# Decoder layer with routed experts on one core: the expert tiles' four steps in another order, their expert numbers loaded ahead

## The chip, the cores and the metric

One core of one Trainium2 chip. The metric is the device time of one execution in microseconds, smaller is better. The kernel before was timed three times: 1101.00, 1101.93 and 1102.92 us, median 1101.93 us.

## What is computed

A decoder layer over 16 sequences of 128 tokens with 256 features (2048 tokens): latent attention with 32 heads, a WKV recurrence against the context, and a mixture of experts with a shared expert. Only the last part bears on the change:

```python
router_logits = x @ Wr                                   # 8 experts
probs = jax.nn.softmax(router_logits, axis=-1)
routing_weights, selected = jax.lax.top_k(probs, 2)
C = einsum('tk,tke->te', routing_weights, one_hot(selected, 8))
expert_out = vmap(lambda wg, wu, wd: (silu(x @ wg) * (x @ wu)) @ wd)(Wg, Wu, Wd)   # 256 -> 176 -> 256
moe_out = einsum('te,eth->th', C, expert_out)
out = moe_out + sigmoid(x @ Wsg) * shared
```

## The kernel before

The program is written by hand for each engine, one instruction stream per engine, tied by semaphores. Its stages follow each other: attention, WKV and routing in waves, the shared expert, then the **expert tiles**, then the combination of each token's two expert rows, and the output.

The routing sorts the 4096 (token, choice) rows by expert into tiles of 128 rows, in a DRAM tensor `hs_d`. There are NT = 39 tiles; a table `tabi` on the chip tells for tile i which block of `hs_d` holds it (row 0) and whose expert weights it needs (row 1). A tile takes this path, where j is its number:

- SP (line 570) loads tile j's 128 rows of 258 numbers into slot `j % RING` of `rows`, with RING = 6. Before that it waits on `y_out` of this slot (line 569): tile j-6 must have been written out.
- PE **rT** (line 1794): two 128x128 transposes. ACT **hTh** (line 1381) copies them out rounded, DVE **hTl** (line 1166) makes the rest that the rounding left. DVE `row_at` (line 1164) makes the addresses of the tile's outputs.
- PE **gu** (line 1388, `ps<-eg`): six matmuls of 352 columns against the expert's gate and up weights; the weights' address comes from a register. ACT **gated** (1377), DVE **acts** (1160).
- PE **aT** (line 1770): two transposes. ACT **ah** (1372), DVE **al** (1154).
- PE **dn** (line 1388, `ps<-ed`): six matmuls of 256 columns against the down weights. ACT **yrow** (1366) scales the result.
- POOL (line 741) scatters `yrow` to DRAM `ys_d` by an indirect DMA, which increments `y_out` when it has landed.

The steps of several tiles are interleaved by rounds. In round i, PE goes through dn of tile i-3, aT of tile i-2, gu of tile i-1, rT of tile i, in this order, the latest step first; ACT and DVE likewise. `hTh`, `hTl`, `gated`, `acts`, `ah` and `al` have two buffers each, and the PSUM banks of rT, gu and aT one each, so that rT of tile i also waits for hTl of tile i-1 and gu of tile i-1 for acts of tile i-2. PE gets the expert numbers in registers by loads from `tabi`, eight at a time (AT_ONCE = 8), in line 1776, ahead of gu of tiles 0, 8, 16, 24 and 32.

Of the kernel before, what the change touches and what calls it, by code (L numbers as in the profile page):

```python
# [17 lines left out]
ALU = mybir.AluOpType  # L18
ACT = mybir.ActivationFunctionType
AX = mybir.AxisListType  # L20

B, S, D = 16, 128, 256
TOK = B * S
KT = D // 128
# [10 lines left out]
E, TOPK, FE, FS = 8, 2, 176, 704  # L35
# [55 lines left out]
NT = TOK * TOPK // 128 + E - 1  # L91
HT = TOK * E // 128
RING = 6
# [5 lines left out]
AT_ONCE = 8  # L99
# [50 lines left out]
def decoder_program(nc, xT_d, ctx_d, td_d, tf_d, qaw_d, qaln_d, kvw_d, kvln_d, head_d, wr_d,  # L150
                    wgu_d, wd_d, rope_d, mask_d, ident_d, low_d, sel_d, out_d):
    stack = ExitStack()
    with stack:
# [8 lines left out]
        ident = sb(stack, "ident", [128, 128])  # L162
# [35 lines left out]
        tabi = sb(stack, "tabi", [128, 2, NT], I32)  # L198

        after = ExitStack()  # L200
        rows = sb(after, "rows", [128, RING, RW])
        hTh = sb(after, "hTh", [128, 2, D], F32R)
        hTl = sb(after, "hTl", [128, 2, D], F32R)
        gated = sb(after, "gated", [128, 2, FE])
        acts = sb(after, "acts", [128, 2, 256])
        ah = sb(after, "ah", [128, 2, 256], F32R)
        al = sb(after, "al", [128, 2, 256], F32R)
        yrow = sb(after, "yrow", [128, YR, D])
        spare_i = sb(after, "spare_i", [128, NT], I32)
        spare = sb(after, "spare", [128, NT])  # L210
        row_at = sb(after, "row_at", [128, RING], I32)
# [22 lines left out]
        p = sb(att, "p", [128, 2, HG, S])  # L234
# [38 lines left out]
        eg = sb(ffn, "eg", [128, E, 2, KT, 2 * FE], F32R)  # L273
# [33 lines left out]
        rows_in = [sem(f"rows_in{i}") for i in range(RING)]  # L307
# [54 lines left out]
        EGU_BANK, EAT_BANK, EY_BANK, ET_BANK = 0, 1, 2, 7  # L362

        def bank(i):
            return ps[:, i, :]
# [4 lines left out]
        def f32(ap):  # L370
            return ap.bitcast(F32)
# [31 lines left out]
        def now(eng, s, value):  # L403

            if not (isinstance(value, int) and value <= 0):
                eng.wait_ge(s, value)
# [341 lines left out]
        def _(dve):  # L748
# [342 lines left out]
            for n in range(NQ):  # L1091
                c, k = n // BQ, n % BQ
# [55 lines left out]


            for i in range(NT + 2):  # L1150
                if 0 <= i - 2:
                    j = i - 2
                    dve.wait_ge(ah_set, j + 1)
                    dve.tensor_tensor(al[:, j % 2, :], bank(EAT_BANK)[:, 0:256], f32(ah[:, j % 2, :]), ALU.subtract
                                      ).then_inc(al_set, 1)
                if 0 <= i - 1 < NT:
                    j = i - 1
                    dve.wait_ge(gated_set, j + 1)
                    now(dve, aT_done, j - 1)
                    dve.tensor_tensor(acts[:, j % 2, 0:FE], gated[:, j % 2, :], bank(EGU_BANK)[:, FE:2 * FE], ALU.mult  # L1160
                                      ).then_inc(acts_set, 1)
                if i < NT:
                    dve.wait_ge(hTh_set, i + 1)
                    dve.tensor_tensor(row_at[:, i % RING:i % RING + 1], rows[:, i % RING, D:D + 1], spare[:, i:i + 1],
                                      ALU.min)
                    dve.tensor_tensor(hTl[:, i % 2, :], bank(ET_BANK)[:, 0:D], f32(hTh[:, i % 2, :]), ALU.subtract
                                      ).then_inc(hTl_set, 1)
            for c in range(NCH):
                for m in range(KT):
                    dve.wait_ge(comb_done, c + 1)  # L1170
# [6 lines left out]
        def _(act):  # L1177
# [129 lines left out]
            for n in range(NQ):  # L1307
                c, k = n // BQ, n % BQ
# [49 lines left out]


            for i in range(NT + 3):  # L1360
                if 0 <= i - 3:
                    j = i - 3
                    act.wait_ge(dn_done, j + 1)
                    if j >= YR:
                        act.wait_ge(y_out[(j - YR) % RING], 16 * ((j - YR) // RING + 1))
                    act.activation(yrow[:, j % YR, :], bank(EY_BANK + j % 2)[:, 0:D], ACT.Copy,  # L1366
                                   scale=rows[:, j % RING, D + 1:]).then_inc(yrow_set, 1)
                if 0 <= i - 2 < NT:
                    j = i - 2
                    act.wait_ge(aT_done, j + 1)  # L1370
                    now(act, dn_done, j - 1)
                    act.activation(ah[:, j % 2, :], bank(EAT_BANK)[:, 0:256], ACT.Copy).then_inc(ah_set, 1)
                if 0 <= i - 1 < NT:
                    j = i - 1
                    act.wait_ge(gu_done, j + 1)
                    now(act, acts_set, j - 1)
                    act.activation(gated[:, j % 2, :], bank(EGU_BANK)[:, 0:FE], ACT.Silu).then_inc(gated_set, 1)
                if i < NT:
                    act.wait_ge(rT_done, i + 1)
                    now(act, gu_done, i - 1)  # L1380
                    act.activation(hTh[:, i % 2, :], bank(ET_BANK)[:, 0:D], ACT.Copy).then_inc(hTh_set, 1)

# [1 line left out]
        def _(pe):  # L1386
            def mm(out, lhsT, rhs, start, stop, **kw):
                return pe.matmul(out, lhsT, rhs, start=start, stop=stop, **kw)  # L1388
# [151 lines left out]
            for u in range(NCH + 2):  # L1540
# [11 lines left out]
                if u >= 2:  # L1552
# [3 lines left out]
                    for b in range(BC):  # L1556
                        last = pe.transpose(bank(RQ_BANK)[:, b * KVLR:(b + 1) * KVLR], ckn[:, b * S:(b + 1) * S],
                                            ident[0:KVLR, 0:KVLR])
# [101 lines left out]
            for n in range(NQ):  # L1660
                c, k = n // BQ, n % BQ
# [87 lines left out]
            pe.wait_ge(hrow_set, NW)  # L1749
            pe.wait_ge(z_added, KT * NCH)  # L1750
            expert = {}
            for i in range(NT + 3):
                if 0 <= i - 3:
                    j = i - 3
                    pe.wait_ge(al_set, j + 1)
                    now(pe, yrow_set, j - 1)
                    for k in range(2):
                        rows_h, rows_l = (a[:, j % 2, 128 * k:128 * (k + 1)] for a in (ah, al))
                        wh, wl = (ed[:, bass.ds(expert[j], 1), n, k, :].rearrange("p a n -> p (a n)") for n in range(2))
                        out = bank(EY_BANK + j % 2)[:, 0:D]  # L1760
                        mm(out, rows_h, wh, k == 0, False)
                        mm(out, rows_h, wl, False, False)
                        last = mm(out, rows_l, wh, False, k == 1)
                    last.then_inc(dn_done, 1)
                if 0 <= i - 2 < NT:
                    j = i - 2
                    pe.wait_ge(acts_set, j + 1)
                    now(pe, al_set, j)
                    for k in range(2):
                        last = pe.transpose(bank(EAT_BANK)[:, 128 * k:128 * (k + 1)],  # L1770
                                            acts[:, j % 2, 128 * k:128 * (k + 1)], ident[:, :])
                    last.then_inc(aT_done, 1)
                if 0 <= i - 1 < NT:
                    j = i - 1
                    if j % AT_ONCE == 0:
                        _, values = nc.values_load_multi_w_load_instructions(
                            tabi[0:1, 1, j:min(j + AT_ONCE, NT)], engines=[mybir.EngineType.PE], min_val=0, max_val=E - 1,
                            skip_runtime_bounds_check_because="a sum over experts of which at most one is taken")
                        expert.update(enumerate(values, j))
                    pe.wait_ge(hTl_set, j + 1)  # L1780
                    now(pe, acts_set, j)
                    for k in range(KT):
                        toks_h, toks_l = (a[:, j % 2, 128 * k:128 * (k + 1)] for a in (hTh, hTl))
                        wh, wl = (eg[:, bass.ds(expert[j], 1), n, k, :].rearrange("p a n -> p (a n)") for n in range(2))
                        out = bank(EGU_BANK)[:, 0:2 * FE]
                        mm(out, toks_h, wh, k == 0, False)
                        mm(out, toks_h, wl, False, False)
                        last = mm(out, toks_l, wh, False, k == KT - 1)
                    last.then_inc(gu_done, 1)
                if i < NT:  # L1790
                    pe.wait_ge(rows_in[i % RING], 16 * (i // RING + 1))
                    now(pe, hTl_set, i)
                    for k in range(KT):
                        last = pe.transpose(bank(ET_BANK)[:, 128 * k:128 * (k + 1)],  # L1794
                                            rows[:, i % RING, 128 * k:128 * (k + 1)], ident[:, :])
                    last.then_inc(rT_done, 1)
            for c in range(NCH):
                pe.wait_ge(ys_in[c], 16 * TOPK)
                now(pe, comb_added, KT * (c - 1))
                for m in range(KT):  # L1800
                    for b in range(BC):
                        for k in range(TOPK):
                            last = mm(bank(4 + 2 * (c % 2) + m)[:, b * S:(b + 1) * S],
                                      ysr[:, c, k, b, 128 * m:128 * (m + 1)], ident[:, :], k == 0, k == TOPK - 1)
# [73 lines left out]
```

## Time and profile before

| | |
|---|---|
| median of 3 runs | 1101.93 us (1101.00 to 1102.92) |
| the profiled execution's own time | 1098.72 us |
| its span | 1096.9 us |
| first transpose of the expert tiles | 950.09 us from the span's start |
| end of the last yrow | 1066.88 us |
| PE / DVE / ACT / POOL busy in the span | 88 / 62 / 45 / 52% |

All times below are microseconds from the start of the span. Durations come from this one execution. It is 3.21 us shorter than the median of the runs.

### The profile page before, as it was taken

The page shows a single profiled execution, that of the slowest core. Times are in us where ns is not written, and L with a number is a line of the kernel's source. Part 1 is how long each engine was busy: PE and PEld are TensorE (multiplying, and loading weights), DVE is VectorE, ACT ScalarE, POOL GpSimd, SP SyncE. Part 2 cuts the span into 40 slices and gives each one's busy share as a digit, 9 for nine tenths or more (in the row PEclk, how much of TensorE's full clock was granted, in tenths as well). Part 3 has the DMA queues.
Part 4 walks back from the last instruction along what each step waited for, and adds up shares of the span by engine and source line. Part 5 has one row for each costly group of instructions (what it writes and reads, how often), then busy time and mean ns, then how long its engine had stood idle before and what let it go on. Part 6 is the DMA issues. An engine that isn't in the chain of part 4 may idle for free.

```text
span 1096.9 us, 17486 instructions
## 1 busy us (share of the span) xinstructions
PE 961.7 (88%) x5345; PEld 724.9 (66%) x5345; DVE 680.1 (62%) x1381; ACT 495.0 (45%) x1689; POOL 574.1 (52%) x541
## 2 busy tenths in 40 slices
PE   6999799999979889979889989888768789799975
PEld 3657577777657657657667667666546567588865
DVE  1255666666697797687697688787255762244431
ACT  1212256555545555545455555556345333244440
POOL 1111555555566676666675767666376664133330
PEclk9987799999999999999999999999888899899998
DMA  9994175565434334424423633421121121023326
GB/s 284 253 249 150 39 215 189 158 228 169 128 84 131 106 90 137 112 77 119 137 80 97 187 96 99 133 77 49 45 55 50 56 64 53 0 83 95 91 82 231
DMA packets 79354, 130.97 MB, mean 119 GB/s; under 512 B 10624, under 2 KB 47936, under 8 KB 79264
## 3 DMA queue, kind: packets, MB, share of 16 engines
q1 hardware_dynamic: 62800, 82.76, 27.6%
q0 software_dynamic: 16464, 47.10, 14.0%
q8 instruction: 46, 0.75, 0.3%
q14 instruction: 44, 0.36, 0.1%
HBM read 71.98 MB, written 41.06 MB: 103 GB/s over the span
## 4 chain that ended last, share of the span: by engine, by line
PE 46%; POOL 18%; issue 16%; DVE 13%; DMA 4%; ACT 2%; SPq 1%; POOLq 0%; DVEq 0%; ACTq 0%
PE ps L1388 41%; POOL qa L631 6%; POOL p L636 4%; DMA qs<-qt 3%; PE ps L1506 2%; POOL hs L681 2%; DVE qt L835 2%; PE ps L1770 1%; DVE nmax L841 1%; DVE ps L1075 1%; PE ps L1794 1%; POOL wo L703 1%; DVE qa L832 1%; POOL v L664 1%; POOL g L661 1%
## 5 line engine op out<-in xcount | busy, mean ns | idle before, releaser
L636 POOL TENSOR_TENSOR p<-p,pinv 128x512 f32<-128x512 f32 x128 | 133.0, 1039 | 198.3 <-DVE pinv L848 198.1
L1237 ACT ACTIVATE p<-ps,nmax 128x128 f32<-128x128 f32 x512 | 180.8, 367 | 111.1 <-DVE nmax L841 108.3
L631 POOL TENSOR_TENSOR qa<-qa,qs 128x512 f32<-128x512 f32 x128 | 163.5, 1277 | 42.3 <-DMA qs<-qt 42.0
L1388 PEld LDWEIGHTS ps<-ka,qa 128*128 128x128 f32 x1024 | 139.3, 197 | 3.6
L1388 PE MATMUL ps<-ka,qa 128*128 128x128 f32 x1024 | 137.6, 279 | 0.0
L1251 ACT ACTIVATE oTh<-ps 128x256 fp32r<-128x256 f32 x128 | 49.0, 383 | 184.5 <-PE ps L1388 184.5
L1506 PE MATMUL ps<-ident,p 128*128 128x128 f32 x512 | 82.9, 285 | 53.3 <-POOL p L636 53.0
L832 DVE TENSOR_TENSOR qa<-ps,rope 128x512 f32<-128x512 f32 x128 | 87.0, 679 | 62.7 <-PE ps L1388 61.6
L1388 PE MATMUL ps<-qn1h,mw 128*128 128x512 f32 x256 | 116.3, 454 | 4.5 <-DVE qt L835 3.0
L1506 PEld LDWEIGHTS ps<-ident,p 128*128 128x128 f32 x512 | 58.1, 142 | 93.7 <-POOL p L636 76.7
L1237 ACT ACTIVATION_READ_ACCUMULATOR p<-ps,nmax 128x1 f32 x512 | 105.1, 205 | 0.0
L1388 PE MATMUL ps<-oTh,wo 128*128 128x512 f32 x256 | 98.9, 428 | 0.9 <-DVE oTl L853 0.9
L841 DVE TENSOR_REDUCE nmax<-ps 128x4 f32<-128x512 f32 x128 | 88.5, 691 | 6.1 <-PE ps L1388 2.3
L835 DVE TENSOR_TENSOR qt<-ps,rope 64x512 f32<-64x512 f32 x128 | 88.9, 694 | 4.5 <-DMA qs<-qt 0.5
L1388 PE MATMUL ps<-pT,ckv 128*64 128x256 f32 x512 | 84.1, 407 | 2.2 <-ACT pT L1244 2.0
L1244 ACT ACTIVATE pT<-ps 128x512 f32<-128x512 f32 x128 | 77.7, 607 | 17.3 <-PE ps L1506 16.8
L1388 PE MATMUL ps<-qn,mw 128*128 128x512 f32 x256 | 84.1, 411 | 0.0
L741 POOL DMA_INDIRECT ys<-yrow,row_at x39 | 38.0, 975 | 85.2 <-ACT yrow L1366 85.2
L1388 PEld LDWEIGHTS ps<-oTh,wo 128*128 128x128 f32 x256 | 49.2, 192 | 34.7 <-issue 23.9
L853 DVE TENSOR_TENSOR oTl<-ps,oTh 128x256 fp32r<-128x256 f32 x128 | 54.3, 424 | 28.0 <-ACT oTh L1251 24.7
L1388 PEld LDWEIGHTS ps<-qn1h,mw 128*128 128x128 f32 x256 | 50.9, 199 | 15.1 <-issue 8.2
L1388 PEld LDWEIGHTS ps<-qn,mw 128*128 128x128 f32 x256 | 50.9, 199 | 12.1
(230 smaller groups left out, 1994.2 us busy)
## 6 DMA issues: line engine op xcount, KB each, us to landing
mw<-mws POOLq DMA_DIRECT2D x24, 1024.0 KB, 5.5
hs<-hrow SPq DMA_DIRECT2D x64, 258.0 KB, 9.0
qs<-qt SPq DMA_DIRECT2D x256, 64.0 KB, 2.0
wo<-wos POOLq DMA_DIRECT2D x24, 512.0 KB, 4.1
mws<-mw SPq DMA_DIRECT2D x8, 1024.0 KB, 8.2
raw_m<-in_head SPq DMA_DIRECT2D x8, 896.0 KB, 6.3
raw_v<-in_head SPq DMA_DIRECT2D x8, 640.0 KB, 6.4
rows<-hs SPq DMA_DIRECT2D x39, 129.0 KB, 2.1
```

The source lines that it names most:

```text
L631: pool.tensor_tensor(query, query, qs[:, job % 2, :], ALU.subtract).then_inc(q_set, 1)
L636: pool.tensor_tensor(p[:, n % 2, :, :], p[:, n % 2, :, :], pinv[:, n % 2, :].unsqueeze(2).to_broadcast([128, HG, S]), ALU.mult).then_inc(s ...
L741: pool.indirect_dma_start(ys_d, bass.IndirectOffsetOnAxis(row_at[:, i % RING:i % RING + 1], 0), yrow[:, i % YR, :], None, bounds_check=TOP ...
L832: dve.tensor_tensor(by_b(qa[:, par, job % HG, :]), by_b(query_bank(job)), over_b(rope[:, 0, :]), ALU.mult).then_inc(qcos_set, 1)
L835: dve.tensor_tensor(by_b(qt[KVLR:, job % 2, :]), by_b(query_bank(job)[KVLR:, :]), over_b(rope[KVLR:, 1, :]), ALU.mult).then_inc(qt_set, 1)
L841: dve.tensor_reduce(nmax[:, n % 2, :], bank(S_BANK + n % 2).rearrange("p (h k) -> p h k", h=HG), AX.X, ALU.max, negate=True).then_inc(max_ ...
L853: dve.tensor_tensor(oTl[:, par, :, b * S:b * S + S], bank(PV_BANK)[:, 0:NP * S].rearrange("p (a s) -> p a s", a=NP), f32(oTh[:, par, :, b ...
L1237: last = act.activation(p[:, n % 2, hd, :], bank(S_BANK + n % 2)[:, hd * S:hd * S + S], ACT.Exp, bias=nmax[:, n % 2, hd:hd + 1], accum_out ...
L1244: act.activation(pT[:, n % 2, :, :].rearrange("p h q -> p (h q)"), bank(PT_BANK), ACT.Copy).then_inc(pT_set, 1)
L1251: act.activation(oTh[:, par, :, b * S:b * S + S], bank(PV_BANK)[:, 0:NP * S].rearrange("p (a s) -> p a s", a=NP), ACT.Copy).then_inc(oTh_s ...
L1388: return pe.matmul(out, lhsT, rhs, start=start, stop=stop, **kw)
L1506: last = pe.transpose(bank(PT_BANK)[:, j * S:(j + 1) * S], p[:, n % 2, j, :], ident[:, :])
```

## The change

The four steps of a round go in the order of a tile's path, on PE, ACT and DVE: rT of tile i, gu of tile i-1, aT of tile i-2, dn of tile i-3, each still a round apart. In gu and dn the third of each three matmuls is now the one with the low part of the weights. DVE makes `row_at` behind hTl. The loads of all 39 expert numbers stand before the first round.

```diff
 # DVE
             for i in range(NT + 2):
-                if 0 <= i - 2:
-                    j = i - 2
-                    dve.wait_ge(ah_set, j + 1)
-                    dve.tensor_tensor(al[:, j % 2, :], bank(EAT_BANK)[:, 0:256], f32(ah[:, j % 2, :]), ALU.subtract
-                                      ).then_inc(al_set, 1)
+                if i < NT:
+                    dve.wait_ge(hTh_set, i + 1)
+                    dve.tensor_tensor(hTl[:, i % 2, :], bank(ET_BANK)[:, 0:D], f32(hTh[:, i % 2, :]), ALU.subtract
+                                      ).then_inc(hTl_set, 1)
+                    dve.tensor_tensor(row_at[:, i % RING:i % RING + 1], rows[:, i % RING, D:D + 1], spare[:, i:i + 1],
+                                      ALU.min)
                 if 0 <= i - 1 < NT:
...
-                if i < NT:
...
+                if 0 <= i - 2:
...
 # ACT
             for i in range(NT + 3):
+                if i < NT:
...
+                    act.activation(hTh[:, i % 2, :], bank(ET_BANK)[:, 0:D], ACT.Copy).then_inc(hTh_set, 1)
+                if 0 <= i - 1 < NT:
...
+                    act.activation(gated[:, j % 2, :], bank(EGU_BANK)[:, 0:FE], ACT.Silu).then_inc(gated_set, 1)
+                if 0 <= i - 2 < NT:
...
+                    act.activation(ah[:, j % 2, :], bank(EAT_BANK)[:, 0:256], ACT.Copy).then_inc(ah_set, 1)
                 if 0 <= i - 3:
...
-                if 0 <= i - 2 < NT:
...
-                if 0 <= i - 1 < NT:
...
-                if i < NT:
...
 # PE
             pe.wait_ge(z_added, KT * NCH)
             expert = {}
+            for j in range(0, NT, AT_ONCE):
+                _, values = nc.values_load_multi_w_load_instructions(
+                    tabi[0:1, 1, j:min(j + AT_ONCE, NT)], engines=[mybir.EngineType.PE], min_val=0, max_val=E - 1,
+                    skip_runtime_bounds_check_because="a sum over experts of which at most one is taken")
+                expert.update(enumerate(values, j))
             for i in range(NT + 3):
+                if i < NT:
+                    pe.wait_ge(rows_in[i % RING], 16 * (i // RING + 1))
+                    now(pe, hTl_set, i)
...
+                    last.then_inc(rT_done, 1)
+                if 0 <= i - 1 < NT:
+                    j = i - 1
+                    pe.wait_ge(hTl_set, j + 1)
+                    now(pe, acts_set, j)
...
+                        mm(out, toks_h, wh, k == 0, False)
+                        mm(out, toks_l, wh, False, False)
+                        last = mm(out, toks_h, wl, False, k == KT - 1)
+                    last.then_inc(gu_done, 1)
+                if 0 <= i - 2 < NT:
...
+                    last.then_inc(aT_done, 1)
                 if 0 <= i - 3:
                     j = i - 3
                     pe.wait_ge(al_set, j + 1)
...
                         mm(out, rows_h, wh, k == 0, False)
-                        mm(out, rows_h, wl, False, False)
-                        last = mm(out, rows_l, wh, False, k == 1)
+                        mm(out, rows_l, wh, False, False)
+                        last = mm(out, rows_h, wl, False, k == 1)
                     last.then_inc(dn_done, 1)
-                if 0 <= i - 2 < NT:
...
-                if 0 <= i - 1 < NT:
-                    j = i - 1
-                    if j % AT_ONCE == 0:
...
-                if i < NT:
...
```

Each step keeps its own waits and its own semaphores.

PE at the start of the expert tiles, as a difference (- before, + changed). L1794 and L1762 are rT, L1776 and L1753 the loads of expert numbers.

```order
 L1388 MATMUL ps<-acth,wfl 128x512
-L1794 MATMUL ps<-ident,rows 128x128 [waits z_added,hrow_set,rows_in0,table_set,piece_l]
-L1794 MATMUL ps<-ident,rows 128x128
-L1776 TENSOR_LOAD tabi
+L1753 TENSOR_LOAD tabi [waits hrow_set,z_added,table_set,piece_l]
+L1753 TENSOR_LOAD tabi x4
+L1762 MATMUL ps<-ident,rows 128x128 [waits rows_in0]
+L1762 MATMUL ps<-ident,rows 128x128
+L1762 MATMUL ps<-ident,rows 128x128 [waits hTl_set,rows_in1]
```

All five loads now stand ahead of the first transpose, and behind the wait for z_added.

PE in a middle round before: from rT of tile 8 to gu of tile 8. `ps<-ed` is dn (here of tile 6), L1770 is aT (tile 7), `ps<-eg` is gu.

```order
L1794 MATMUL ps<-ident,rows 128x128 [waits hTl_set,rows_in2]
...
L1388 ISA [waits yrow_set,al_set]
L1388 MATMUL ps<-ed,ah 128x256
...
L1388 MATMUL ps<-ed,al 128x256
L1770 MATMUL ps<-ident,acts 128x128 [waits al_set,acts_set]
L1770 MATMUL ps<-ident,acts 128x128
L1776 TENSOR_LOAD tabi
L1388 ISA [waits acts_set,hTl_set]
L1388 MATMUL ps<-eg,hTh 128x352
```

What stood here is a whole round, with one of the four loads inside the loop. The same round of PE changed, from rT of tile 8 on. L1762 is rT, L1782 is aT.

```order
L1762 MATMUL ps<-ident,rows 128x128 [waits hTl_set,rows_in2]
L1762 MATMUL ps<-ident,rows 128x128
L1388 ISA [waits acts_set,hTl_set]
L1388 MATMUL ps<-eg,hTh 128x352
...
L1782 MATMUL ps<-ident,acts 128x128 [waits al_set,acts_set]
L1782 MATMUL ps<-ident,acts 128x128
L1388 ISA [waits yrow_set,al_set]
L1388 MATMUL ps<-ed,ah 128x256
L1388 MATMUL ps<-ed,al 128x256
```

Before, dn of tile j-2 followed rT of tile j at once, and gu closed the round. Changed, rT of tile j is followed by gu of tile j-1, aT of tile j-2 and dn of tile j-3: between rT of tile j+3 and dn of tile j there are a gu and an aT, and rT of tile j+3 takes the place that rT of tile j+2 had.

## Rows read from the trace of the kernel before

**Rows 1.** The chain that ended last: start us, us, what.

```profile
950.09 0.67 PE ps L1794 x2
...
975.18 1.91 issue
...
1063.93 0.45 PE ps L1770 x2
...
1066.40 0.48 ACT yrow L1366
```

**Rows 2.** Timeline of one round, all engines: start us, us, engine line op.

```profile
988.36 0.58 PE L1388 MATMUL ps<-eg,hTh 128*128 x2
...
989.43 0.38 PE L1794 MATMUL ps<-ident,rows 128*128 128x128 f32 x2
...
989.57 0.48 PE L1388 MATMUL ps<-ed,ah 128*128 x2
...
989.85 0.39 ACT L1381 ACTIVATE hTh<-ps 128x256 fp32r<-128x256 f32 x1
...
990.34 0.42 DVE L1166 TENSOR_TENSOR hTl<-ps,hTh 128x256 fp32r<-128x256 f32 x1
...
990.37 0.44 PE L1770 MATMUL ps<-ident,acts 128*128 128x128 f32 x2
990.56 0.47 ACT L1366 ACTIVATE yrow<-ps,rows 128x256 f32<-128x256 f32 x1 [0.33 <-PE ps L1388]
...
990.90 0.59 PE L1388 MATMUL ps<-eg,hTh 128*128 x2
```

**Rows 3.** Timeline of POOL: the scatters of tiles 0, 11, 12 and 32.

```profile
961.21 1.01 POOL L741 DMA_INDIRECT ys<-yrow,row_at  x1 [15.82 <-ACT yrow L1366]
...
991.81 0.97 POOL L741 DMA_INDIRECT ys<-yrow,row_at  x1 [1.55 <-ACT yrow L1366]
994.34 0.97 POOL L741 DMA_INDIRECT ys<-yrow,row_at  x1 [1.56 <-ACT yrow L1366]
...
1052.69 0.97 POOL L741 DMA_INDIRECT ys<-yrow,row_at  x1 [1.57 <-ACT yrow L1366]
```

**Rows 4.** Timeline of SP's queue: the row loads of tiles 6, 18 and 38.

```profile
963.83 0.34 SPq L570 DMA_DIRECT2D rows<-hs  x1
...
998.88 0.34 SPq L570 DMA_DIRECT2D rows<-hs  x1
...
1055.46 0.34 SPq L570 DMA_DIRECT2D rows<-hs  x1
```

**Rows 5.** DMA issues, 950 to 1070: median us to landing last.

```profile
rows<-hs SPq DMA_DIRECT2D x33, 129.0 KB, 2.1
```

**Rows 6.** The loads of expert numbers: min/median/max ns, first and last start.

```profile
L1776 PEldq TENSOR_LOAD <-tabi x5: 1980/2071/2123, 950.1 to 1044.4; - x5
```

**Rows 7.** Windows: us, busy of PE, PEld, DVE, ACT, POOL, then granted clock.

```profile
977.10:980.50 3.40, 3.40 (x14) 3.33 (x14) 0.76 (x3) 0.70 (x2) 0.06 (x1) 0.51 0.37 97
...
1044.80:1048.00 3.20, 1.39 (x10) 1.30 (x10) 0.45 (x2) 0.61 (x3) 0.97 (x1) 1.00 0.45 128
```

**Rows 8.** Timeline of PE around a rise of the clock, 956 to 963.

```profile
956.06 0.95 PE L1388 MATMUL ps<-eg,hTh 128*128 x2
...
957.98 0.63 PE L1794 MATMUL ps<-ident,rows 128*128 128x128 f32 x2
958.26 0.78 PE L1388 MATMUL ps<-ed,ah 128*128 x2
...
959.69 0.57 PE L1770 MATMUL ps<-ident,acts 128*128 128x128 f32 x2
...
961.08 0.38 PE L1794 MATMUL ps<-ident,rows 128*128 128x128 f32 x2
961.28 0.51 PE L1388 MATMUL ps<-ed,ah 128*128 x2
...
962.10 0.38 PE L1770 MATMUL ps<-ident,acts 128*128 128x128 f32 x2
```

More of the change, by code:

```diff
@@ L1161, in _ @@
                                       ).then_inc(acts_set, 1)
-                if i < NT:
[L1163 to L1167, printed above, removed]
+                if 0 <= i - 2:
+                    j = i - 2
+                    dve.wait_ge(ah_set, j + 1)
+                    dve.tensor_tensor(al[:, j % 2, :], bank(EAT_BANK)[:, 0:256], f32(ah[:, j % 2, :]), ALU.subtract
+                                      ).then_inc(al_set, 1)
             for c in range(NCH):
@@ L1360, in _ @@
             for i in range(NT + 3):
+                if i < NT:
+                    act.wait_ge(rT_done, i + 1)
+                    now(act, gu_done, i - 1)
+                    act.activation(hTh[:, i % 2, :], bank(ET_BANK)[:, 0:D], ACT.Copy).then_inc(hTh_set, 1)
+                if 0 <= i - 1 < NT:
+                    j = i - 1
+                    act.wait_ge(gu_done, j + 1)
+                    now(act, acts_set, j - 1)
+                    act.activation(gated[:, j % 2, :], bank(EGU_BANK)[:, 0:FE], ACT.Silu).then_inc(gated_set, 1)
+                if 0 <= i - 2 < NT:
+                    j = i - 2
+                    act.wait_ge(aT_done, j + 1)
+                    now(act, dn_done, j - 1)
+                    act.activation(ah[:, j % 2, :], bank(EAT_BANK)[:, 0:256], ACT.Copy).then_inc(ah_set, 1)
                 if 0 <= i - 3:
@@ L1367, in _ @@
                                    scale=rows[:, j % RING, D + 1:]).then_inc(yrow_set, 1)
-                if 0 <= i - 2 < NT:
[L1369 to L1372, printed above, removed]
-                if 0 <= i - 1 < NT:
-                    j = i - 1
-                    act.wait_ge(gu_done, j + 1)
-                    now(act, acts_set, j - 1)
-                    act.activation(gated[:, j % 2, :], bank(EGU_BANK)[:, 0:FE], ACT.Silu).then_inc(gated_set, 1)
-                if i < NT:
-                    act.wait_ge(rT_done, i + 1)
-                    now(act, gu_done, i - 1)
-                    act.activation(hTh[:, i % 2, :], bank(ET_BANK)[:, 0:D], ACT.Copy).then_inc(hTh_set, 1)
         @block.tensor
@@ L1751, in _ @@
             expert = {}
-            for i in range(NT + 3):
+            for j in range(0, NT, AT_ONCE):
[3 more added lines that the diff above has]
+                expert.update(enumerate(values, j))
+            for i in range(NT + 3):
+                if i < NT:
+                    pe.wait_ge(rows_in[i % RING], 16 * (i // RING + 1))
+                    now(pe, hTl_set, i)
+                    for k in range(KT):
+                        last = pe.transpose(bank(ET_BANK)[:, 128 * k:128 * (k + 1)],
+                                            rows[:, i % RING, 128 * k:128 * (k + 1)], ident[:, :])
+                    last.then_inc(rT_done, 1)
+                if 0 <= i - 1 < NT:
+                    j = i - 1
+                    pe.wait_ge(hTl_set, j + 1)
+                    now(pe, acts_set, j)
+                    for k in range(KT):
+                        toks_h, toks_l = (a[:, j % 2, 128 * k:128 * (k + 1)] for a in (hTh, hTl))
+                        wh, wl = (eg[:, bass.ds(expert[j], 1), n, k, :].rearrange("p a n -> p (a n)") for n in range(2))
+                        out = bank(EGU_BANK)[:, 0:2 * FE]
+                        mm(out, toks_h, wh, k == 0, False)
[3 more added lines that the diff above has]
+                if 0 <= i - 2 < NT:
+                    j = i - 2
+                    pe.wait_ge(acts_set, j + 1)
+                    now(pe, al_set, j)
+                    for k in range(2):
+                        last = pe.transpose(bank(EAT_BANK)[:, 128 * k:128 * (k + 1)],
+                                            acts[:, j % 2, 128 * k:128 * (k + 1)], ident[:, :])
+                    last.then_inc(aT_done, 1)
                 if 0 <= i - 3:
@@ L1761, in _ @@
                         mm(out, rows_h, wh, k == 0, False)
-                        mm(out, rows_h, wl, False, False)
-                        last = mm(out, rows_l, wh, False, k == 1)
+                        mm(out, rows_l, wh, False, False)
+                        last = mm(out, rows_h, wl, False, k == 1)
                     last.then_inc(dn_done, 1)
-                if 0 <= i - 2 < NT:
[L1766 to L1772, printed above, removed]
-                if 0 <= i - 1 < NT:
-                    j = i - 1
-                    if j % AT_ONCE == 0:
[L1776 to L1789, printed above, removed]
-                if i < NT:
[L1791 to L1796, printed above, removed]
             for c in range(NCH):
```

## The prediction

> **What bounds the kernel now.** The change touches only the expert tiles, so I read the profile for that stage alone. First the chain of waits: the stage runs from the first transpose at 950.09 to the end of the last yrow, 1066.40 + 0.48 = 1066.88 [rows 1], 116.8 us for 39 tiles. On the chain stand PE's matmuls and, ahead of tile 8 and of tiles 16, 24 and 32 in the same way, a gap of PE put down to "issue", 1.91 us [rows 1]. In it PE's sequencer loads the next eight expert numbers, 2.07 us in the median of the five loads [rows 6].
>
> Then the timeline of one round [rows 2]. gu starts at 988.36 and again at 990.90: a round is 2.54 us. PE looks full, but it is not what sets the round: gu waits for hTl of the same tile. Read the circle from the rows: gu 988.36, rT behind it 989.43, hTh 989.85, hTl 990.34 to 990.76, next gu 990.90. aT had started at 990.37 and a pair of transposes holds PE for about 0.2 us, so PE is idle for 0.3 us and released by hTl. This circle exists because rT stands right ahead of the gu that needs it, with only dn and aT between.
>
> Last, the circle through memory, which costs nothing now. Tile j+6 can be loaded only when tile j is out. yrow of tile 11 starts at 990.56, its scatter on POOL at 991.81: 1.25 us [rows 2, 3]. From the start of a scatter to SP's load of the tile six later: tile 0 at 961.21, tile 6 at 963.83, so 2.62; tile 12 at 994.34, tile 18 at 998.88, so 4.54; tile 32 at 1052.69, tile 38 at 1055.46, so 2.77 [rows 3, 4]. The 33 such distances have a mean of 3.10. The load lands after 2.1 [rows 5], and PE takes it about 0.1 later. From the start of yrow of tile j to the earliest rT of tile j+6 that makes 1.25 + 3.10 + 2.1 + 0.1 = 6.55 us. Before, yrow of tile j starts 1.13 behind rT of tile j+2 (989.43 to 990.56 [rows 2]), so a tile is back 7.7 us behind rT of tile j+2, and needed four rounds, 10.2 us, behind it: 2.5 us to spare.
>
> **The change, part by part.** *The circle through hTl goes.* In the new order rT of tile i is followed by gu, aT and dn of other tiles before anything needs hTl of tile i. What PE itself needs for a round at 2.4 GHz: gu 1.07 (988.36 to 989.43 [rows 2]), rT 0.20, dn 0.82 (961.08, 961.28, 962.10 [rows 8]), aT 0.21 like rT: 2.30 us. By that alone 39 rounds would gain 0.24 us each, 9 us.
>
> *The circle through memory gets longer, and closes.* dn of tile j moves from right behind rT of tile j+2 to behind rT of tile j+3, gu of tile j+2 and aT of tile j+1. So yrow of tile j starts 1.13 + 1.07 + 0.21 = 2.4 us behind rT of tile j+3, and rT of tile j+6 can't start before 2.4 + 6.55 = 8.95 us behind rT of tile j+3. Three rounds therefore last at least 8.95 us, 2.98 us each, where they lasted 7.6. The ring of six row slots, whose one tile more in flight was free before, is now what bounds. Late next behind it would be PE, 6.9 us of every 8.95.
>
> *The loads of expert numbers.* Four stalls inside the loop go, and with them the clock that fell behind some. The five loads now stand behind the wait for z_added and ahead of the first transpose, with nothing beside them: PE's queue is empty, ACT, DVE and POOL wait for rT, only SP has its six slots filled long before. A load waits for its numbers, as the gap shows, so I add them up: 5 x 2.07 = 10.35 us [rows 6], rT of tile 0 at 960.4. If they overlap, it is 2.07 at the least, 8.3 less. I take the full sum, since each was as long as the one row of its kind and the next instruction started behind its end.
> The page "Runtime: NRT & Kernel Launch" of the Trainium skill (section "Instruction fetch mechanics") puts a register load at about 200 ns a register. By it the 39 numbers would be an estimated 7.8 us in place of 10.35, and the predicted time 2.5 us less; the trace's 2.07 us for eight is nearer 260 ns.
>
> *The first three tiles* run at the lower clock, as before. There gu is 1.92, rT 0.28, dn 1.43, aT 0.28 (956.06, 957.98, 958.26, 959.69, and aT as rT [rows 8]). From rT 0 to rT 1 the path through hTl, about 1.6; then rT and gu, 2.2; then rT, gu and aT, 2.5: rT 3 at 960.4 + 6.3 = 966.7.
>
> *The rest at 2.4 GHz:* from rT 3 to rT 36 eleven times 8.95, 98.5, to 1065.2; two more rounds at PE's pace, 4.6, to 1069.8. The end: rT 38, gu, aT, dn, gu again, aT, dn, 0.2 + 2 x 2.1 = 4.4, then from aT of the last tile to the end of its yrow 2.95 (1063.93 to 1066.88 [rows 1]): 1077.2. That is 10.3 us behind the 1066.88 of before.
>
> *The clock.* The row slots give three tiles 2.3 us apart and then a pause: the three that wait together stay together. The pause is 8.95 - 6.9 = 2.05 us. Before, a pause of 1.9 us was followed by the lower clock for 3.4 us behind tile 8 (granted clock 0.51), and so behind the second and third, while behind the fourth it stayed at 1.00 [rows 7]. At 1.2 GHz the stretch from rT to yrow takes 0.08 + 0.85 + 0.07 + 0.6, some 1.5 us more [rows 2, 8], and it lies in the circle, which is thereby longer. It is at most 11 x 1.5 = 16 us, at least nothing. I take half of it, 8, since not each pause costs the clock and not each low stretch meets the whole of the circle's part on PE.
>
> *At nothing:* the other order of the three matmuls (six and four register instructions in each group as before; PE has 2 us to spare in three rounds, and if it had not, a few hundredths a round), row_at behind hTl (0.08 earlier for hTl, not on the path any more), ACT's and DVE's orders (each step still follows PE's), POOL (0.97 us a round), and the combination behind the stage, which starts from the last scatter as before.
>
> **The sum.** 10.3 + 8 = 18 us more: 1098.72 + 18 = 1116.7 for an execution like the profiled one, and 1101.93 + 18 = **1120** for the median, as the profiled one was 3.2 under its median.
>
> **The rivals.**
> A, the forecast: ring and clock, 1120. Chance 0.54.
> B: the ring bounds, but the pauses even out to some 0.7 us a round as landings scatter (2.62 to 4.54 above), and the clock stays up. For it: the 0.3 us of idle in each round before left the clock at 1.00. Against: nothing pulls three tiles apart but chance. 1101.93 + 10.3 = 1112. Chance 0.23.
> C: the loads overlap, against the 2.07 us of each, with the ring and the clock as in A: 1120 - 8.3 = 1112. Chance 0.10.
> D, faster: the ring does not bind, and PE runs at 2.30 us a round. It decides at 6.9 us from rT j+3 to rT j+6, which is if scatter, receipt and load together take 4.5 us in place of 6.55. Then 950.09 + 10.35 + 6.3 + 35 x 2.3 + 7.35 = 1054.6 for the stage's end, 12.3 less: 1090. Against: even the shortest distances in the rows make 1.25 + 2.62 + 2.1 + 0.1 = 6.07. Chance 0.06.
> E: ring and clock, and late landings besides: with three tiles in step one late landing holds all, where 2.5 us of slack took up a 4.54 before. Up to 16 for the clock and some 5 for that: 1101.93 + 10.3 + 16 + 5 = 1133. Chance 0.07.
>
> **How the numbers follow.** The range begins where B and C meet short landings: B with 2.62 in place of 3.10 throughout is 11 x 0.48 = 5 under 1112, 1107, and C with nothing lost to the clock 1104; so 1105. It ends at E, 1133. A measurement tells some 0.2% here, 2.2 us. Faster is D: 0.06. Within 0.2% needs C with no loss of clock and short landings: 0.03. Slower: 0.91.
>
> **What would show it.** Five loads end to end ahead of the first transpose, about 10 us. SP's waits for the scatters pass on to PE: rT waits for the DMA into rows, 2 us at every third tile, three rT 2.3 apart and 8.95 or more from each third to the next. No gap of PE "issue" inside the loop. More stretches at the lower clock than the four of before. I am wrong if rT lies 2.3 us apart throughout, if rows land ahead of their use, or if the loads take 2 to 4 us together.

## The result, and the profile after

The changed kernel takes 1117.37 us (median of 4 runs, 1115.16 to 1119.21) against 1102.43 of the kernel before on the same chip: a ratio of 1.0146, 95% interval 1.0121 to 1.0170, so 13 to 19 us slower. The forecast was 1120, in a range of 1105 to 1133. The spans of the two profiled executions differ by 17.8 us (1114.7 and 1096.9). One execution of the kernel short_ring7_one_load, further below, took 1440.38 us at a mean granted clock of 0.588 and is left out of its median and ratio.

From the end of the last addition of the shared expert (z_added) to the end of the last yrow it was 117.0 us before and is now 133.8 (951.12 to 1084.91). The rest of the 17.8 is 1.3 us by which the stage begins later, which no line of the change explains, less a little behind it. The chain that ended last now reads (start us, us, what):

```profile
949.83 1.30 DVE x L1125 x2
951.13 10.10 issue
961.22 0.67 PE ps L1762 x2
```

The 10.10 us of "issue" are the five loads, one behind the other. In the view of this line (min/median/max ns, first and last start):

```profile
L1753 PEldq TENSOR_LOAD <-tabi x5: 1695/1940/2124, 951.3 to 959.5; - x5
```

Four loads of eight numbers and one of seven: they don't overlap, and the last, with a number less, takes 1.70 us, 0.24 less than the median. Before, one such load made the gap of 1.91 [rows 1, 6].

One turn of the circle through memory, from the same view:

```profile
1026.92 0.44 PE ps L1762 x2
1027.36 0.99 PE ps L1388 x6
1028.34 0.22 PE ps L1782 x2
1028.56 0.73 PE ps L1388 x6
1029.31 0.48 ACT yrow L1380
...
1029.85 0.72 issue
1030.57 3.05 DMA ys<-yrow,row_at
...
1033.79 2.18 DMA rows<-hs
...
1036.01 0.44 PE ps L1762 x2
```

Read it as the forecast's list: rT, gu, aT, dn take 2.4 us to yrow (1026.92 to 1029.31). From the start of yrow to the scatter's DMA it is 1.26 us, from there to SP's load 3.22, and from the load until PE starts on the rows 2.2, at 1036.01. That is 9.09 us for three rounds. Before, PE's matmuls made up the chain almost alone; in this stage now a scatter and a row load stand in it for each turn, ten of them one behind the other.

The waits between 950 and 1080 (engine line waited for: us in total, times, longest us):

```profile
PEld ps L1762 <- DMA rows<-hs: 28.0, 25, 2.6
PE ps L1762 <- DMA rows<-hs: 22.8, 24, 2.4
```

Before, PE waited for no row load in the loop. Now it waits at 24 of the 39 tiles. And the clock, in the windows (us, busy of PE, PEld, DVE, ACT, POOL, granted clock):

```profile
961.00:970.80 9.80, 7.89 (x27) 6.62 (x28) 3.06 (x11) 2.56 (x7) 0.00 (x0) 0.50 0.00 0
970.80:994.70 23.90, 18.08 (x127) 16.62 (x126) 9.12 (x30) 11.14 (x32) 7.83 (x8) 1.00 0.25 73
994.70:998.10 3.40, 3.40 (x17) 3.33 (x15) 1.25 (x4) 1.05 (x4) 0.00 (x0) 0.50 0.43 116
998.10:1066.40 68.30, 52.75 (x361) 48.03 (x360) 26.93 (x90) 32.35 (x90) 22.38 (x23) 1.00 0.29 86
1066.40:1069.80 3.40, 3.40 (x16) 3.40 (x15) 1.26 (x5) 1.51 (x4) 0.38 (x1) 0.51 0.30 78
```

The first tiles run at 1.2 GHz for some 10 us behind the first transpose, as before. Inside the loop only two stretches of 3.4 us do. Before there were three, behind tiles 8 [rows 7], 16 and 24; this is the second, in the same view of the kernel before:

```profile
1000.90:1004.40 3.50, 3.50 (x17) 3.44 (x17) 0.83 (x3) 1.50 (x4) 0.00 (x0) 0.52 0.42 105
```

So the sign that the forecast named, more such stretches than before, did not come, and that the pauses would cost 8 us of clock is wrong.

### The profile page after: what moved, and what is told of

Same layout as the page of the kernel before. It is cut to its first block, busy times and chain, and to the rows that moved or that the text cites. A ratio compares the mean times of both kernels' runs of the same rounds, so it can differ in the third digit from the quotient of the medians.

```text
span 1114.7 us, 17486 instructions
## 1 busy us (share of the span) xinstructions
PE 960.2 (86%) x5345; PEld 725.2 (65%) x5345; DVE 680.8 (61%) x1381; ACT 498.6 (45%) x1689; POOL 574.1 (52%) x541
## 4 chain that ended last, share of the span: by engine, by line
PE 38%; POOL 19%; issue 17%; DVE 13%; DMA 9%; ACT 3%; SPq 1%; POOLq 0%; DVEq 0%; ACTq 0%
PE ps L1388 35%; POOL qa L631 6%; POOL p L636 4%; DMA qs<-qt 3%; DMA ys<-yrow,row_at 3%; DMA rows<-hs 2%; PE ps L1506 2%; POOL hs L681 2%; DVE qt L835 1%; DVE ps L1075 1%; DVE nmax L841 1%; POOL wo L703 1%; DVE qa L832 1%; POOL mw L695 1%; ACT p L1237 1%
## 5 line engine op out<-in xcount | busy, mean ns | idle before, releaser
L1244 ACT ACTIVATE pT<-ps 128x512 f32<-128x512 f32 x128 | 77.8, 608 | 17.8 <-PE ps L1506 17.4
```

The costliest lines, as they stand in the source:

```text
L1244: act.activation(pT[:, n % 2, :, :].rearrange("p h q -> p (h q)"), bank(PT_BANK), ACT.Copy).then_inc(pT_set, 1)
```

## The experiments

All stand beside runs of the kernel before on their own chip, and the ratio is to those. Their medians were 1101.00 us for the first four experiments in the order of the text, 1101.27 for old_row_at_last, new_ring7_old_products and short_one_load, and 1101.08 for the others. A ratio can differ from the quotient of the two medians by up to 0.4%, so kernels that lie within a few us of each other are not ranked here. The rounds in this table are the mean from rT of tile 3 to rT of tile 36 in the profiled execution, the stage is from z_added to the end of the last yrow.

| kernel | median us | ratio, 95% interval | mean round | stage |
|---|---|---|---|---|
| before | 1102.43 | | 2.86 | 117.0 |
| the change | 1117.37 | 1.0146 (1.0121 to 1.0170) | 3.10 | 133.8 |
| new_ring7 | 1092.05 | 0.9921 (0.9891 to 0.9951) | 2.34 | 106.8 |
| new_ring5 | 1180.89 | 1.0733 (1.0693 to 1.0772) | 4.95 | 198.7 |
| new_loads_in_loop | 1117.71 | 1.0178 (1.0137 to 1.0219) | 3.30 | 132.7 |
| old_loads_ahead | 1099.71 | 0.9989 (0.9964 to 1.0014) | 2.54 | 116.3 |
| old_ring7 | 1103.33 | 0.9998 (0.9969 to 1.0027) | 2.83 | 116.0 |
| old_row_at_last | 1099.45 | 0.9974 (0.9948 to 1.0000) | 2.74 | 112.5 |
| new_ring7_old_products | 1093.95 | 0.9933 (0.9910 to 0.9956) | 2.35 | 107.5 |
| short_order | 1098.86 | 0.9972 (0.9945 to 0.9999) | 2.50 | 114.1 |
| new_ring7_one_load | 1084.53 | 0.9844 (0.9797 to 0.9891) | 2.40 | 99.6 |
| short_one_load | 1086.86 | 0.9873 (0.9826 to 0.9920) | 2.40 | 101.4 |
| short_ring7_one_load | 1086.14 | 0.9828 (0.9790 to 0.9865) | 2.41 | 101.9 |

### Is it the row slots? One more, one less

```diff
# new_ring7 (new_ring5 has RING = 5 and no other edit)
-RING = 6
+RING = 7
...
-        rows_in = [sem(f"rows_in{i}") for i in range(RING)]
-        y_out = [sem(f"y_out{i}") for i in range(RING)]
+        rows_in = [sem(f"rows_in{i}") for i in range(6)] + x_in[:RING - 6]
+        y_out = [sem(f"y_out{i}") for i in range(6)]
...
+        y_out = y_out + mw_in[:RING - 6]
```

Lines that begin with # in these diffs are labels and are not in the kernels. The seventh slot's two semaphores are ones that earlier stages have done with; their waits count from the value at which those leave them.

> The changed kernel with seven row slots in place of six, nothing else. Theory (the circle through memory bounds): rT of tile j+7 can start 8.95 us behind rT of tile j+3, so four rounds and not three share the circle, 2.24 us each, under PE's 2.30: PE bounds, with little left for late landings. 36 rounds behind the first tiles then take 2.3 to 2.5 us in place of 3.1: 22 to 28 us less than the changed kernel, about 1092 us, 10 us under the kernel before. Rival (the loss is the 10 us of loads and a slower clock, and the wait for rows only takes up time that would go elsewhere): within 3 us of the changed kernel, 1115 or more.

> The changed kernel with five row slots. Theory: rT of tile j+5 starts no earlier than 8.95 us behind rT of tile j+3, so two rounds take 8.95, 4.5 each in place of 3.1: some 34 rounds of 1.4 us more, 45 to 60 us slower than the changed kernel, 1163 to 1177 us, more if the clock falls in the longer pauses. Rival (the slots are not what bounds): within 5 us of the changed kernel.

The seventh slot turns 15 us lost into 9 us gained. PE hardly waits for rows any more (waits of new_ring7, 970 to 1050):

```profile
PEld ps L1773 <- DMA rows<-hs: 3.1, 8, 0.6
PE ps L1773 <- DMA rows<-hs: 1.3, 6, 0.4
```

and between two aT in its timeline lie 2.19 us:

```profile
1006.59 0.38 PE L1793 MATMUL ps<-ident,acts 128*128 128x128 f32 x2
1006.73 0.36 PE L1399 MATMUL ps<-ed,ah 128*128 x1
...
1007.52 0.38 PE L1773 MATMUL ps<-ident,rows 128*128 128x128 f32 x2
1007.72 0.42 PE L1399 MATMUL ps<-eg,hTh 128*128 x1
...
1008.78 0.38 PE L1793 MATMUL ps<-ident,acts 128*128 128x128 f32 x2
```

aT 0.14, dn 0.79, rT 0.20, gu 1.06. That is PE's own round, 0.1 less than forecast, mainly as aT holds it for 0.14 and not 0.21. The mean round is 2.34, as some rounds of 2.5 and more stand between those of 2.2.

With five slots the kernel loses 64 us more than with six, above the 45 to 60 expected. PE's pauses, one for every two tiles, are now 2.9 to 4.4 us, and the clock comes down again and again: the granted clock over 970 to 1030 is 0.84, where the change had 1.00 outside its two stretches. One turn, for two tiles, in the chain of new_ring5:

```profile
1012.45 0.48 ACT yrow L1380
...
1013.70 2.41 DMA ys<-yrow,row_at
...
1016.27 2.24 DMA rows<-hs
...
1018.56 0.44 PE ps L1762 x2
1019.00 1.76 PE ps L1388 x6
1020.75 0.43 PE ps L1782 x2
1021.18 1.29 PE ps L1388 x6
...
1022.50 0.48 ACT yrow L1380
```

Here gu is 1.76 and dn 1.29, and the turn 10.05 us. The scatter's leg takes 2.6 us and the load's 2.3, about what they took in the change; from rT to yrow it is 3.9 in place of 2.4. So the 1.5 us that the circle takes more at 1.2 GHz, which the forecast gave to the change itself, are real, but they are paid again and again only with five slots.

### What do the loads cost, and where?

new_loads_in_loop is the changed kernel with the old place of the loads; old_loads_ahead is the kernel before with the new place.

```diff
# new_loads_in_loop, PE (old_loads_ahead: the same lines the other way in the old order)
             expert = {}
-            for j in range(0, NT, AT_ONCE):
...
                 if 0 <= i - 1 < NT:
                     j = i - 1
+                    if j % AT_ONCE == 0:
+                        _, values = nc.values_load_multi_w_load_instructions(
+                            tabi[0:1, 1, j:min(j + AT_ONCE, NT)], engines=[mybir.EngineType.PE], min_val=0, max_val=E - 1,
...
+                        expert.update(enumerate(values, j))
                     pe.wait_ge(hTl_set, j + 1)
```

> The changed kernel with the loads of the expert numbers back in the loop, eight ahead of every eighth gu; the order of the steps stays changed. Theory (the loads cost 9.9 us ahead of the loop, and in the loop a load of 2 us falls partly into the pause that the row slots leave): first tile 9.9 us earlier, five loads that cost 0 to 2 us each, so 2 to 8 us less than the changed kernel, 1109 to 1115. Rival A (loads in front are free as they overlap other work): equal to the changed kernel or slower. Rival B (the loads are the main loss, order free): about 1103, as the kernel before.

> The kernel before with all five loads ahead of the loop; the order of the steps stays as before. Theory: 9.9 us more in front, against 0.7 + 4 x 1.6 of stalls and three stretches at the lower clock of some 1.4 us each less: 7.1 + 4.2 = 11.3, so between 3 us less and 1 us more than the kernel before, 1099 to 1103. Rival (the loads ahead are most of the change's loss): 8 us or more above the kernel before.

In the old order the place is neutral, as forecast: the stage is 0.7 us shorter, the interval holds 1. All rounds from the fourth on are then 2.52 to 2.55 us and no low stretch of the clock is left in the loop. In the new order I expected 2 to 8 us and got nothing that can be measured. The first rT is 10 us earlier, but the mean round is 3.30 in place of 3.10, so that from rT 3 to rT 36 it takes 6.8 us more, and the three rounds before take 2.0 more. A load stands between rT of tile j+1 and gu of tile j, in the circle through memory, and does not fall into its pause. The chain of new_loads_in_loop around one:

```profile
978.13 0.04 issue
978.17 0.45 PE ps L1757 x2
...
979.06 0.44 DVE hTl L1153
979.50 1.20 issue
980.70 1.28 PE ps L1388 x6
981.98 0.43 PE ps L1782 x2
```

From rT 978.17 to the matmuls at 980.70 are 2.5 us where 0.4 stood. The clock has a part too: in this loop the granted clock is 0.50 to 0.51 for 17 us in four stretches (from 981.7, 1005.6, 1043.2 and 1053.4), where the change has 6.8 us in two. How much of the 6.8 us longer rounds is the loads and how much the clock was not taken apart. So moving the loads is no part of the change's loss: in either place they cost about 10 us, clock included. Against the old order with the loads in front (old_loads_ahead) the change's stage is 133.8 to 116.3. What differs is the order of the steps, and besides it the order of the products and the place of row_at, which the next controls show to cost nothing.

### Controls: does anything else gain?

old_ring7 is the kernel before with the first diff above. old_row_at_last swaps two instructions of DVE in the old order, new_ring7_old_products puts the three products of gu and dn back into their old order.

```diff
# old_row_at_last
-                    dve.tensor_tensor(row_at[:, i % RING:i % RING + 1], rows[:, i % RING, D:D + 1], spare[:, i:i + 1],
-                                      ALU.min)
                     dve.tensor_tensor(hTl[:, i % 2, :], bank(ET_BANK)[:, 0:D], f32(hTh[:, i % 2, :]), ALU.subtract
                                       ).then_inc(hTl_set, 1)
+                    dve.tensor_tensor(row_at[:, i % RING:i % RING + 1], rows[:, i % RING, D:D + 1], spare[:, i:i + 1],
+                                      ALU.min)
# new_ring7_old_products, in gu; the same in dn
-                        mm(out, toks_l, wh, False, False)
-                        last = mm(out, toks_h, wl, False, k == KT - 1)
+                        mm(out, toks_h, wl, False, False)
+                        last = mm(out, toks_l, wh, False, k == KT - 1)
```

> The kernel before with seven slots. Theory: in the old order a tile is back 2.5 us ahead of its use, and the seventh slot gives nothing: within 2 us of the kernel before. Rival (late landings already cost something in the old order, as seven slots gain wherever they are): 4 us or more less.

> The kernel before with one part of the change: DVE makes row_at behind hTl. Theory: in the old order the circle through hTl sets the round, and row_at stands 0.08 us in it: rounds of 2.46 in place of 2.54, some 35 of them, 2 to 3 us less than the kernel before. Rival (PE's own work sets the old round): rounds stay at 2.54 and the time stays.

> The changed kernel with seven slots, where PE bounds the round at 2.20 us, and the old order of the three matmuls in gu and dn (high x high, high x low weights, low x high). Theory (the order of the products costs nothing or a few hundredths): rounds of 2.20 to 2.30 us and 0 to 3 us above the same kernel with the new order (1092, rounds of 2.20, mean 2.34). Rival (the new products' order is what shortened PE's round from the 2.30 that the rows of before gave): rounds of exactly 2.30, 3 to 4 us above.

The seventh slot gives nothing in the old order: a ratio of 0.9998. Whether it counts depends on the order of the steps. row_at behind hTl shortens the old round as the circle through hTl says; the timeline of old_row_at_last:

```profile
1012.01 0.42 DVE L1164 TENSOR_TENSOR hTl<-ps,hTh 128x256 fp32r<-128x256 f32 x1
1012.12 0.44 PE L1770 MATMUL ps<-ident,acts 128*128 128x128 f32 x2
1012.35 0.15 DVE L1166 TENSOR_TENSOR row_at<-rows,spare 128x1 int32<-128x1 f32 x1
1012.58 0.59 PE L1388 MATMUL ps<-eg,hTh 128*128 x2
...
1014.50 0.42 DVE L1164 TENSOR_TENSOR hTl<-ps,hTh 128x256 fp32r<-128x256 f32 x1
```

Nearly all of its rounds are 2.46 to 2.48 us (2.49 here) against 2.54 [rows 2]; the time, 0.26% less, has an interval that just reaches 1. Its stage is 4.5 us shorter, more than the rounds explain, as its loop has one stretch of 3.4 us at the lower clock (from 1027.4) and not three. The order of the products costs nothing that can be measured: most rounds stay at 2.19 to 2.21, and the two kernels' intervals overlap.

### Another order, and one number at a time

short_order keeps six slots, and brings dn a round forward: a round is aT of tile i-2, rT of tile i, gu of tile i-1, dn of tile i-2. ah of a tile and al have rT and gu as cover inside the round. The kernels with one_load read the first expert number ahead of the loop and each further one behind the matmuls of a gu.

```diff
# short_order, PE (ACT: ah, hTh, gated, yrow; DVE: al, hTl, row_at, acts)
# before this edit: rT(i), gu(i-1), aT(i-2), dn(i-3)
-            for i in range(NT + 3):
# with it: aT(i-2), rT(i), gu(i-1), dn(i-2)
+            for i in range(NT + 2):
...
# one_load
-            for j in range(0, NT, AT_ONCE):
+            def load_expert(j):
                 _, values = nc.values_load_multi_w_load_instructions(
-                    tabi[0:1, 1, j:min(j + AT_ONCE, NT)], engines=[mybir.EngineType.PE], min_val=0, max_val=E - 1,
+                    tabi[0:1, 1, j:j + 1], engines=[mybir.EngineType.PE], min_val=0, max_val=E - 1,
...
                 expert.update(enumerate(values, j))
+
+            load_expert(0)
...
                     last.then_inc(gu_done, 1)
+                    if i < NT:
+                        load_expert(i)
```

> Six row slots and the loads ahead, as in the changed kernel, but a round goes aT of tile i-2, rT of tile i, gu of tile i-1, dn of tile i-2: dn of a tile comes a round earlier, in the same round as its aT with rT and gu between, on PE, ACT and DVE. Theory (what counts is how many rounds a tile's row slot is held): yrow of tile j now starts 0.2 + 1.0 + 0.8 + 0.2 = 2.2 us behind rT of tile j+2, rT of tile j+6 can start 8.7 us behind rT of tile j+2, so four rounds share the circle, 2.18 us each, and PE bounds at 2.2 to 2.4: 22 to 30 us less than the changed kernel, 1087 to 1095. Rival (the new order is slow for another reason than the slots, such as late landings or the matmuls' order): above 1105.

> The changed kernel with seven slots, and the expert numbers loaded one at a time: the first ahead of the loop, each next one behind the matmuls of a gu. Theory: a load takes 0.24 us a number (2.0 us for eight), PE's sequencer does it while the matmuls issued before still run, so nearly all of the 10 us in front goes: 8 to 10 us less than with seven slots and the loads ahead (1092), 1082 to 1084. Rival A (a load waits until PE's queue is empty, or has a fixed cost of some 1.5 us): 39 times 0.5 to 1.5 us more, 1100 or above. Rival B (each costs its 0.24 us in full): about 1092.

> The shorter order of a round with six slots as in the changed kernel, and one expert number a round. Theory: rounds of 2.40 us, with a longer one where a landing is late, and the 10 us of loads gone: 8 to 11 us less than short_order (1099), 1088 to 1091, some 10 under the kernel before. Rival (the loads in the rounds cost what they cost in front): as short_order.

> The three together: the shorter order of short_order, seven slots, one expert number a round. Theory: PE bounds every round at 2.2 us, the loads are hidden: stage of 39 x 2.2 + 10 for the start at the lower clock and 5 for the end, 100 us against 117 of before: 1081 to 1085. If a gain of the seventh slot remains beside the shorter order, it shows as the rounds of 2.5 us going. Rival (the aT of the round now waits for acts, a stall each round): rounds of 2.4 to 2.5 us, 1090.

short_order undoes the loss without more memory, 1098.86 us, but misses the 1087 to 1095 expected. The slots are no longer the bound: PE waits for a row load three times between 970 and 1050, 1.7 us in all. The round is 2.39 to 2.41 and not 2.2, as aT now comes right behind dn and waits for acts (timeline of short_order):

```profile
1011.35 0.34 DVE L1166 TENSOR_TENSOR acts<-gated,ps 128x176 f32<-128x176 f32 x1 [0.28 <-ACT gated L1374]
...
1011.74 0.20 PEld L1763 LDWEIGHTS ps<-ident,acts 128*128 128x128 f32 x2 [0.16 <-DVE acts L1166]
```

The expectation for short_ring7_one_load names this stall as its rival, and it should have been summed here: 2.40 less 2.20 is 0.2 us a round, 7 to 8 us over 39 tiles. Against new_ring7 the stage is 7.3 us longer (114.1 and 106.8), 1.8 of it in the first three rounds.

One number at a time hides most of the loads. In new_ring7_one_load (min/median/max ns):

```profile
L1764 PEldq TENSOR_LOAD <-tabi x39: 299/440/710, 952.4 to 1044.5; - x39
```

A load of one number takes 0.30 us at least and 0.44 in the median; together that is more than the 10 us of before, but beside matmuls that are already queued. The stage falls from 106.8 to 99.6 us, 7.2 and not the 8 to 10 expected: the mean round goes from 2.34 to 2.40, 2 us in all. How much of that is the loads is open, as one late row load alone makes a round of 3.67. The median, 1084.53 us, is just above the 1082 to 1084 expected, and 1.6% under the kernel before (0.9797 to 0.9891). short_one_load does as well with six slots, 1086.86, a little better than the 1088 to 1091 expected: its rounds are 2.39 to 2.42. With both, short_ring7_one_load, they are the same but for one of 2.48, and there is no further gain that can be measured. It misses the 1081 to 1085 expected, and its rival's cause is the one that holds: the stall for acts is its bound. The intervals of the three kernels overlap, so none of them can be called the fastest.

## Why the prediction was right in its cause, and where its terms were off

**The ring of row slots bounds the changed kernel.** Right, and shown: PE waits for `rows` at 24 tiles, the chain goes round through scatter and load, a slot more gives 25 us in the new order and nothing in the old one, a slot less costs 64. The turn was put at 8.95 us. From rT of a tile to the rT three later it is 8.4 to 9.2 us for 22 of the 33 tiles from tile 6 on, and 9.3 to 10.9 for the other 11, most of which lie behind a late landing or a stretch at the lower clock.

**The loads ahead of the loop** were put at 10.35 us, and are 9.9 from the first start to the last end, 10.1 on the chain. By the page "Runtime: NRT & Kernel Launch" of the Trainium skill (section "Instruction fetch mechanics"), which puts a register load at about 200 ns a register, it would have been an estimated 7.8; the trace has 1.94 us for eight, 0.24 each.

**The clock** is the term that was mis-sized: 8 us forecast, as half of eleven turns at 1.5 us. Only two stretches of 3.4 us came, of which, as the distance from rT to yrow shows, one delayed a turn by 1.5 us (tile 11) and the other two turns by 0.75 each (tiles 34 and 35), 3 us at most. Two steps behind this term failed.

The first is that three tiles in step stay together and pause at every third tile. PE stood idle for 1.6 us or more ahead of rT at six tiles (6, 11, 14, 17, 28 and 34) and not at eleven. The tiles were in step at first (rounds of 4.1, 2.6, 2.2 us from tile 16 on) and lay apart evenly later (2.9, 2.6, 2.9, 2.8 from tile 23 on), which is rival B's mechanism; then a late landing made a long pause again, ahead of tile 28.

The second is that half of the pauses cost the clock. Of the six, two were followed by 1.2 GHz (1.77 us at tile 11, 2.37 at tile 34). The one at tile 28 was not, though it is the second longest (in the timeline of PE):

```profile
1046.28 0.44 PE L1762 MATMUL ps<-ident,rows 128*128 128x128 f32 x2 [2.18 <-DMA rows<-hs]
```

Why some pauses bring the clock down and others not, no run here shows.

**What filled the gap** are terms that were too small. From rT 3 to rT 36 it took 102.3 us, 3.8 above the 98.5 without the clock's term. Low clock and late landings share these, and how they share them was not taken apart. Of the ten row loads on the chain three took 3.7 to 4.0 us where the forecast had 2.1 throughout, and nothing was left to take that up:

```profile
990.36 3.66 DMA rows<-hs
...
1042.39 3.84 DMA rows<-hs
...
1060.97 4.00 DMA rows<-hs
```

The start from rT 0 to rT 3 took 7.4 us and not 6.3. The forecast left out a wait: gu of tile 1 needs the PSUM bank of gu of tile 0, which acts of tile 0 must have read. rT of tile 2 starts at 965.12, and gu of tile 1 only at 966.30:

```profile
965.36 0.33 ACT gated L1369
965.71 0.35 DVE acts L1161
966.06 0.24 issue
966.30 2.12 PE ps L1388 x6
```

The two rounds behind rT 36 took 6.2 and not 4.6, as they too waited for rows; the end took 7.8 and not 7.35. Stage: 10.1 + 7.4 + 102.3 + 6.2 + 7.8 = 133.8. The forecast's terms make 10.35 + 6.3 + 98.5 + 4.6 + 7.35 = 127.1 and, with 8 for the clock, 135.1. That the total came so near is in part luck: a clock term too large and the other terms, too small by 6.7 in sum, nearly cancel.

**PE's own round** was put at 2.30 and is 2.19 to 2.20. It did not matter, since PE doesn't bound here; it does in new_ring7.

**The rivals.** C, overlapping loads, is refuted, as is D, a ring that doesn't bind; D's 1090 is what the order gives once the ring has a slot more. A and B, with 1120 and 1112, lie on either side of the 1117 measured: a ring as in both, pauses that even out in part as in B, and late landings from E.

## What to carry to other kernels

In a software pipeline, a round that takes the newest tile's step first and the oldest's last gives each result more time before it is needed, but it holds each tile's buffers longer. Before reordering, follow one slot of each ring from the first use of its data through release and reload to its next use. Here a slot is used again after six rounds, and three of them pass before the round in which its tile has dn. The rest of the way (rT, gu and aT of that round, then dn, yrow, scatter and reload) was put at 8.95 us and must fit into the other three, which makes 2.98 us a round against 2.2 us of work. Seven slots, or an order with dn a round earlier, leave it four.

Work that is moved out of a loop is only free if something runs beside it in its new place. Here nothing did; split to one number a round and issued behind queued matmuls, most of it disappeared.

## What the runs showed of the hardware beyond the forecast

- PE's register loads from SBUF: 1.94 us for eight numbers, 1.70 for seven, 0.30 at the least for one. Several in a row do not overlap.
- With five slots the granted clock was 0.84 over 970 to 1030, with pauses of PE of 4.4 us at the longest. With six, two of the six pauses of 1.6 to 2.4 us were followed by a stretch at 1.2 GHz.
- The start of the stage moved from 949.8 to 959.6 us between the profiled executions of kernels whose code ahead of it is the same. Comparing the stage alone, from z_added on, is sharper than comparing spans.
